# Softmax row sums on TensorE: 32-row output blocks, a DMA on the way back, and no VectorE pre-sum for the first query tile

**Profile.** How to read it: one execution, slowest core, us unless ns; L and a number is a source line. 1 busy time by engine, 2 the same in 40 slices (tenths; PEclk the granted TensorE clock), 3 DMA queues, 4 the chain that set the end, 5 groups by cost and what they waited for, 6 DMA issues and landing times.

```text
span 519.2 us, 8312 instructions
## 1 busy us (share of the span) xinstructions
PE 501.3 (97%) x2944; PEld 383.7 (74%) x2944; DVE 433.8 (84%) x882; ACT 230.9 (44%) x361; POOL 115.4 (22%) x114
## 2 busy tenths in 40 slices
PE   6999999998989999999999999999999999999995
PEld 5798998988756656656666666666588788999995
DVE  6289899899978989999898989897833579899986
ACT  4444544445565443435435444534302564545441
POOL 5333367451430000000000000000161133335310
PEclk9889999999999999999999999999999999999999
DMA  8932111000000000000000000000220001111002
GB/s 249 418 114 56 47 40 41 0 1 2 1 0 1 0 3 0 1 0 2 0 1 1 0 2 1 1 1 0 81 82 1 0 21 50 54 40 40 0 0 83
DMA packets 9248, 18.67 MB, mean 36 GB/s; under 512 B 1280, under 2 KB 3328, under 8 KB 9088
## 3 DMA queue, kind: packets, MB, share of 16 engines
q1 hardware_dynamic: 8928, 18.22, 10.6%
q10 hardware_dynamic: 288, 0.02, 0.0%
HBM read 17.20 MB, written 1.05 MB: 35 GB/s over the span
## 4 chain that ended last, share of the span: by engine, by line
PE 87%; DVE 8%; ACT 1%; issue 1%; DMA 1%; SPq 1%; DVEq 0%; ACTq 0%
PE ps L242 21%; PE ps L243 18%; PE ps L244 18%; PE ps L599 12%; PE ps L714 5%; PE ps L621 5%; DVE x L1003 3%; PE ps L566 3%; DVE m_lo L1009 2%; PE ps L569 1%; DMA w_raw<-in_ffn 1%; PE ps L545 1%; PE ps L497 1%; PE ps L454 1%; SPq L278 1%
## 5 line engine op out<-in xcount | busy, mean ns | idle before, releaser
L841 ACT ACTIVATE pr<-ps 128x1024 f32<-128x1024 f32 (+1 forms) x96 | 77.4, 813 | 109.8 <-PE ps L244 109.1
L1003 DVE SCALAR_TENSOR_TENSOR x<-ps,g_now,x 128x256 f32<-128x256 f32 x256 | 105.8, 474 | 15.0 <-PE ps L244 14.0
L315 POOL TENSOR_TENSOR w_hi<-w_raw,ones 128x512 fp32r<-128x512 f32 x35 | 37.2, 1063 | 322.1 <-DMA w_raw<-in_ffn 222.0
L242 PE MATMUL ps<-w_hi,m_hi 128*128 128x256 f32 x288 | 82.3, 286 | 4.5 <-DVE m_lo L1009 4.5
L244 PE MATMUL ps<-w_hi,m_lo 128*128 128x256 f32 x288 | 81.8, 284 | 0.0
L243 PE MATMUL ps<-w_lo,m_hi 128*128 128x256 f32 x288 | 81.8, 284 | 0.0
L1009 DVE TENSOR_TENSOR m_lo<-mm,m_hi 128x512 fp32r<-128x512 f32 x72 | 65.9, 915 | 9.7 <-ACT m_hi L767 8.9
L599 PE MATMUL ps<-pr,vv 128*64 128x512 f32 (+3 forms) x384 | 71.6, 493 | 0.9 <-DVE pr L1132 0.9
L767 ACT CAST m_hi<-mm 128x512 fp32r<-128x512 f32 x72 | 44.8, 622 | 55.1 <-PE ps L244 54.9
L761 ACT ACTIVATE mm<-ps 128x512 f32<-128x512 f32 x72 | 43.1, 599 | 53.3 <-PE ps L244 49.4
L242 PEld LDWEIGHTS ps<-w_hi,m_hi 128*128 128x128 f32 x288 | 55.4, 193 | 9.9 <-issue 4.1
(11 more groups left out here) (130 smaller groups left out, 873.2 us busy)
## 6 DMA issues: line engine op xcount, KB each, us to landing
w_raw<-in_ffn SPq DMA_DIRECT2D x36, 256.0 KB, 2.6
wo<-in_wo SPq DMA_DIRECT2D x1, 2048.0 KB, 13.3
x<-in_x SPq DMA_DIRECT2D x8, 128.0 KB, 2.6
out<-x SPq DMA_DIRECT2D x8, 128.0 KB, 1.9
uq<-in_uq SPq DMA_DIRECT2D x1, 512.0 KB, 6.2
uk<-in_uk SPq DMA_DIRECT2D x1, 512.0 KB, 7.0
qr<-in_qr SPq DMA_DIRECT2D x1, 512.0 KB, 7.8
qs<-in_qs SPq DMA_DIRECT2D x1, 512.0 KB, 8.4
```

What stands on the lines that cost most here:

```text
L242: nc.tensor.matmul(o, ah, bh, start=start, stop=False, skip_group_check=True)
L841: nc.scalar.activation(pr[:, g % NPB, :, 0:w], ps[g % 2][:, :, 0:w], ACT.Exp, scale=SCALE).then_inc(exp_done, 1)
L1003: nc.vector.scalar_tensor_tensor(out=x[:, t, :], in0=unit_out(half if j is None else m, b), scalar=0.5 if j is None else g_now[:, t, j:j + 1],
```

**Starting point.**

- time, median of 3 runs: 517.03 us (516.92 to 518.91)
- the profiled execution's own time: 520.97 us
- its span: 519.2 us
- TensorE matmul busy: 501.3 us, 97%
- VectorE busy: 433.8 us, 84%
- ScalarE busy: 230.9 us, 44%
- mean granted TensorE clock: 0.992 of full speed
- chain that ended last: PE 87%, DVE 8%, others 5%

**Task.**

```python
scores = jnp.einsum('bhqd,bhkd->bhqk', q, k)          # 16 heads, 1024 x 1024
scores = jnp.clip(scores, -80.0, 80.0)
scores = jnp.where(causal[None, None], scores, -jnp.inf)
weights = jax.nn.softmax(scores / jnp.sqrt(jnp.float32(d_qk)), axis=-1)
attn = jnp.einsum('bhqk,bhkd->bhqd', weights, v)
out = attn.transpose(0, 2, 1, 3).reshape(B, S, H * D_H) @ W_O.T
```

**Change tried.** The sums of 15 of the 16 query tiles of a head (all but the second tile of the last pair) are computed in four blocks of 32 PSUM rows (two heads by two alternating sets of 32-query blocks) rather than in two blocks of 64 rows: twice as many matmuls, each over half the columns with 32 columns of ones. The first tile's four steps are each summed on TensorE; `p_acc` holds only the second tile's. The turn is half as wide, the inverse is made for these halves in `rz_part`, and 8 small DMAs per tile spread it to the rows of `rzT`. The turn back and the multiplication come later: those of the first tile in round 0 of the next pair, those of the second in round 3.

```diff
-ACC = (range(KB), range(KB, 2 * KB + 1))
-NA = sum(len(steps) - 1 for steps in ACC)
+ACC = range(KB, 2 * KB + 1)
+NA = len(ACC) - 1
+KR = HALF // BT // 2
+QUARTER_COPIES = [(h, a, to) for h in range(2) for a in range(2) for to in range(2)]
-SUMS_BEFORE = {2: ["acc0"], 5: ["acc1", 9]}
-SUMS_AFTER = {1: ["first"]}
+SUMS_BEFORE = {2: [2, 3], 5: ["acc", 9]}
+SUMS_AFTER = {1: [0, 1]}
...
+def in_quarters(z):
+
+    return z < 2 * NP - 1
+
+
+def turned(z):
+
+    return 16 * len(QUARTER_COPIES) * z if in_quarters(z - 1) else 16 * len(QUARTER_COPIES) * (z - 1) + 1
...
+            for z in range(2 * NP - 1):
+                sp.wait_ge(rz_part_ready, z + 1)
+                if z > 0:
+                    sp.wait_ge(rzb_ready, z)
+                for h, a, to in QUARTER_COPIES:
+                    r, to = h * DL + a * BT, h * DL + to * BT
+                    sp.dma_start(rzT[to:to + BT, a * KR:(a + 1) * KR], rz_part[r:r + BT, :]).then_inc(rzT_ready, 16)
...
+                    quarters = in_quarters(2 * p + (k not in range(KB)))
                     for h in range(2):
-                        if k in ("acc0", "acc1"):
-                            v = p_acc[:, h, q0:q0 + w]
+                        v = p_acc[:, h, :] if k == "acc" else pr[:, (NS * p + k) % NPB, h, 0:w]
+                        if quarters:
+                            v = v.rearrange("p (k a b) -> p a k b", a=2, b=BT)
+                            for a in range(2):
+                                r = h * DL + a * BT
+                                o = ps[2][r:r + BT, 1, q0 // 2:(q0 + w) // 2].rearrange("p (k b) -> p k b", b=BT)
+                                ins = nc.tensor.matmul(o, ones[:, 0:BT], v[:, a], start=first, stop=last,
+                                                       skip_group_check=True)
                         else:
-                            v = pr[:, (0 if k == "first" else NS * p + k) % NPB, h, 0:w]
-                        ins = nc.tensor.matmul(ps[2][h * DL:(h + 1) * DL, 1, q0:q0 + w], ones[:], v, start=first,
-                                               stop=last, skip_group_check=True)
+                            ins = nc.tensor.matmul(ps[2][h * DL:(h + 1) * DL, 1, q0:q0 + w], ones[:], v, start=first,
+                                                   stop=last, skip_group_check=True)
...
                 def invert(z):
                     ve.wait_ge(zT_ready, z + 1)
-                    nc.vector.reciprocal(rzT[:], zT[:, :, 0]).then_inc(rzT_ready, 1)
+                    if in_quarters(z):
+                        if z > 0:
+                            ve.wait_ge(rzT_ready, turned(z))
+                        nc.vector.reciprocal(rz_part[:], zT[:, 0:KR, 0]).then_inc(rz_part_ready, 1)
+                    else:
+                        ve.wait_ge(rzT_ready, turned(z))
+                        nc.vector.reciprocal(rzT[:], zT[:, :, 0]).then_inc(rzT_ready, 1)
...
-                    if i == 0:
-                        accumulate_rows(2 * k + 1)
                     if i == 0 and more:
                         rotate(p + 1, 0)
+                    if i == 0 and p > 0:
+                        turn_back(2 * p - 2)
+                        normalise(2 * p - 2)
                     if i == 1:
-                        accumulate_rows(2 * k)
-                        accumulate_rows(2 * k + 1)
                         if p > 0:
                             turn(2 * p - 1)
...
-                        if p > 0:
-                            turn_back(2 * p - 1)
                     if i == 2:
                         accumulate_rows(2 * k + 1)
...
-                        if p > 0:
-                            normalise(2 * p - 1)
                     if i == 3:
                         accumulate_rows(2 * k)
                         accumulate_rows(2 * k + 1)
+                        if p > 0:
+                            turn_back(2 * p - 1)
+                            normalise(2 * p - 1)
                         turn(2 * p)
...
-                        turn_back(2 * p)
                     if i == 5:
...
-                        normalise(2 * p)
...
+                turn_back(2 * NP - 2)
+                normalise(2 * NP - 2)
                 turn(2 * NP - 1)
                 invert(2 * NP - 1)
                 turn_back(2 * NP - 1)
```

More of the change, by code:

```diff
@@ L51 @@
 NPB = 6
-ACC = (range(KB), range(KB, 2 * KB + 1))
-NA = sum(len(steps) - 1 for steps in ACC)
+ACC = range(KB, 2 * KB + 1)
+NA = len(ACC) - 1
 NG = NS // 2
+KR = HALF // BT // 2
+QUARTER_COPIES = [(h, a, to) for h in range(2) for a in range(2) for to in range(2)]
 UNIT_AT = {0: 0, 1: 1, 3: 2, 5: 3}
-SUMS_BEFORE = {2: ["acc0"], 5: ["acc1", 9]}
-SUMS_AFTER = {1: ["first"]}
+SUMS_BEFORE = {2: [2, 3], 5: ["acc", 9]}
+SUMS_AFTER = {1: [0, 1]}
 SUMS_NEXT = [10, 11]
-SUM_ORDER = ["first", "acc0", "acc1", 9, 10, 11]
+SUM_ORDER = [0, 1, 2, 3, "acc", 9, 10, 11]
 SCALE = 1.0 / float(np.sqrt(np.float32(DH + DR)))
@@ L99, in accumulated @@
 def accumulated(p, s):
-    return NA * p + (max(1, s) if s < KB else s - 1 + (s == KB))
+    return NA * p + max(1, s - KB)
 def build(nc, x_in, router_in, ffn_in, kvq_in, qr_in, qs_in, uq_in, uk_in, uv_in, wo_in, cos_in, sin_in, cosf_in, pick_in, out):
@@ L185, in build @@
         bb = sb("bb", [P, NP, D])
+        rz_part = sb("rz_part", [P, KR])
         rzT = sb("rzT", [P, HALF // BT])
@@ L233, in build @@
         o_taken, o_done = sem("o_taken"), sem("o_done")
-        zT_ready, rzT_ready, rzb_ready = sem("zT_ready"), sem("rzT_ready"), sem("rzb_ready")
+        zT_ready, rz_part_ready, rzT_ready, rzb_ready = (
+            sem("zT_ready"), sem("rz_part_ready"), sem("rzT_ready"), sem("rzb_ready"))
         proj_o, x_attn = sem("proj_o"), sem("x_attn")
@@ L604, in sums @@
                 def sums(p, k):
[L606 to L613, removed]
@@ L614, in sums @@
-                    if k == "acc1":
+                    first, last = k in (0, "acc"), k in (KB - 1, NS - 1)
+                    q0, w = (0, HALF) if k == "acc" else columns(k)
+                    if first and (p > 0 or k == "acc"):
+                        pe.wait_ge(zT_ready, 2 * p + (k == "acc"))
+                    if k == "acc":
                         pe.wait_ge(acc_done, NA * (p + 1))
+                    else:
+                        pe.wait_ge(clip_done, NS * p + k + 1)
+                    quarters = in_quarters(2 * p + (k not in range(KB)))
@@ L832, in expo @@
                         p, s = divmod(g - NPB, NS)
-                        if s in ACC[0] or s in ACC[1]:
+                        if s in ACC:
                             sc.wait_ge(pv_done, g - NPB + 1)
                             sc.wait_ge(acc_done, accumulated(p, s))
-                            if s == 0:
-                                sc.wait_ge(sum_done, summed(p, "first"))
                         else:
@@ L1140, in accumulate_rows @@
                     ve.wait_ge(clip_done, g + 1)
[L1141 to L1144, removed]
+                    v = pr[:, g % NPB, :, :]
+                    if s == KB + 1:
                         if p > 0:
[L1146 to L1150, removed]
-                    else:
-                        ve.wait_ge(acc_done, accumulated(p, s) - 1)
-                        nc.vector.tensor_tensor(to, to, v, ALU.add).then_inc(acc_done, 1)
+                            ve.wait_ge(sum_done, summed(p - 1, "acc"))
+                        nc.vector.tensor_tensor(p_acc[:], pr[:, (g - 1) % NPB, :, :], v, ALU.add).then_inc(acc_done, 1)
+                    else:
+                        ve.wait_ge(acc_done, accumulated(p, s - 1))
+                        nc.vector.tensor_tensor(p_acc[:], p_acc[:], v, ALU.add).then_inc(acc_done, 1)
@@ L1155, in turn @@
                 def turn(z):
                     p, qt = divmod(z, 2)
-                    ve.wait_ge(sum_done, summed(p, "acc0" if qt == 0 else NS - 1))
-                    nc.vector.transpose(zT[:].rearrange("p a b -> p (a b)"), ps[2][:, 1, :]).then_inc(zT_ready, 1)
+                    ve.wait_ge(sum_done, summed(p, KB - 1 if qt == 0 else NS - 1))
+                    w = HALF // 2 if in_quarters(z) else HALF
+                    nc.vector.transpose(zT[:].rearrange("p a b -> p (a b)")[:, 0:w], ps[2][:, 1, 0:w]
+                                        ).then_inc(zT_ready, 1)
@@ L1161, in invert @@
                 def invert(z):
                     ve.wait_ge(zT_ready, z + 1)
-                    nc.vector.reciprocal(rzT[:], zT[:, :, 0]).then_inc(rzT_ready, 1)
-                def turn_back(z):
-                    ve.wait_ge(rzT_ready, z + 1)
-                    nc.vector.transpose(rzb[:], rzT[:].unsqueeze(2).to_broadcast([P, HALF // BT, BT])
-                                        ).then_inc(rzb_ready, 1)
+                    if in_quarters(z):
+                        if z > 0:
+                            ve.wait_ge(rzT_ready, turned(z))
+                        nc.vector.reciprocal(rz_part[:], zT[:, 0:KR, 0]).then_inc(rz_part_ready, 1)
```

(11 more changed lines are left out.)

**Outcome.** The kernel now needs 0.85% more time.

| | before | after |
|---|---|---|
| median of 8 runs each | 517.38 us | 521.74 us |
| ratio to before, 95% interval | | 1.0085 [1.0068, 1.0102] |
| TensorE matmul busy, profiled execution | 501.3 us | 500.2 us |
| VectorE busy, profiled execution | 433.8 us | 416.7 us |

The change makes the kernel slower by 4.4 us (3.5 to 5.3 by the interval). The spans of the two profiled executions, 519.2 and 520.0 us, show little of it: in windows of 13 us TensorE's granted clock fell to 0.87 before and to 0.91 after within the first 40 us, so that the first values matmul of attention starts at 150.92 us before and at 148.52 after, ahead of anything that was changed. So stretches are compared here, not spans.

A forecast was written before the change was run, and what follows sets the result against it. The prediction took TensorE's own work to bound the kernel, with VectorE counting only where it holds TensorE up. Its terms summed as 517.0 - 2.4 - 1.5 + 1.5, about 514.6 us, range 507.5 to 523.0.

The forecast's parts named there:

- half a column's price: Sums of a pair on TensorE: 2560 columns at half of 1.67 ns, 2.1 us, against about 3.2 us before.
- an allowance for short instructions: Sums of a pair on TensorE: 0.4 us added because instructions over 64 or 128 columns miss the full rate.
- One more block size: TensorE in each pair: four places get one more switch of block size, 0.4 us a pair.
- the 2.4 of eight pairs: TensorE's own work in attention: about 0.3 us saved a pair, 2.4 us in eight.
- short holds by VectorE: Inside the values matmuls: VectorE's lighter load wins TensorE 0.2 us a pair, 1.5 us in all.
- The other DMAs: DMAs spreading the inverses before the end of attention: a round or two to land, no time added.
- At the end: Last first-tile inverse: DMAs, turn back and multiplication come before the output projection can start, plus 1.5 us.
- The way to the other side: A pair's 64 short matmuls and loads rate-bound or not four abreast: sums 4.5 us, near 526 us; slower by over 0.5%: 0.28.

**Why the prediction was wrong.**

The prediction was 514.6 us, a gain of 2.4 us; the kernel took 521.74 us, a loss of 4.4. **The main cause is the end of attention: the last first-tile inverse now goes through eight DMAs issued in a row, TensorE stands idle for 3.6 us before the output projection, and its clock then falls. With these eight DMAs and the wait for them left out (the tile then multiplied by an older inverse) the kernel took 515.43 us, beside 517.81 for the kernel before.**

- *Four 32-row blocks run side by side, and a pair's sums cost half a column's price each, plus an allowance for short instructions: about 2.5 us.* Right. They took 2.72 us a pair (10.88 in four pairs), before 3.27. With all sums put back into 64 rows the kernel took 528.19 us.
- *One more block size costs 0.4 us a pair.* Right in kind: the values matmuls grew by 0.26 us a pair. What the other switches cost is inside the 2.72 us and was not separated. With both terms a pair saved 0.28 us; 0.3 was predicted. Over the whole of attention it was 1.5 us and not the 2.4 of eight pairs: the gain lies in the second tile's sums, and the last pair's second tile (one of 16, two for each of eight pairs) keeps its 64 rows, while the first tile's sums, no longer added up by VectorE, cost TensorE 0.5 us (seen in the first pair, 27.19 us against 26.66). The Trainium skill, "TensorEngine Tiling (Array Packing)", Key Properties, says that changing the tiling mode drains TensorE; the trace agrees, with 0.10 us at such a change.
- *TensorE gets back 0.2 us a pair, 1.5 us in all, from short holds by VectorE.* Wrong. With the additions gone but sums in 64 rows, VectorE had 5.9 us less to do in four pairs and the values matmuls took 33.60 us against 33.57. The profile had shown no idle time there; the term had no row behind it. What the additions had spared TensorE came back as its own work instead, 1.29 us a pair with sums in 64 rows.
- *The other DMAs have a round or two to land.* Right. In the middle of attention the time from an inverse to its turn back was 8 to 10 us (186.16 to 194.33, 199.29 to 209.66 us), and the eight DMAs need 4.35 us until the last is issued and 1.74 until it has landed.
- *At the end the DMAs, the turn back and the multiplication add 1.5 us.* This is the step that failed most: the term was mis-sized, 1.5 us against a measured 5.1, of which 3.66 are the later start and 1.44 the clock. No row stood behind the 1.5, and the fall of the clock was in no term. There are eight DMAs on one queue at 0.63 us each, and the inverse was ready at 368.1 us, only some 3 us ahead of the last sums. With four of them issued by ScalarE the gap on TensorE shrank from 4.41 to 2.19 us and the kernel took 517.80 us. With the wait filled by twelve matmuls of the identity the clock stayed up and it took 520.07 us; the wait itself stayed. With 1.5 us here and all else as measured, the kernel would have come out level with the one before (-1.5 + 1.5), not faster: the loss is this term, the missing gain is the short holds and the pairs.
- *The way to the other side: short matmuls bound by instruction rate, near 526 us.* The kernel did end on that side, but not for that reason: a pair's sums took 2.72 us and not 4.5. (By its own figures, 1.3 us more in each of eight pairs, that way leads to 527.4 us.)

The Trainium skill, "DMA: Bandwidth & Descriptors", Issuing engines are not separate DMA queues, says that issuing from several engines saves only the sequencer's time, which is usually small beside the DMA itself. Here it was not small: the last of eight DMAs was issued 4.35 us behind the first, against 1.74 of landing, and two queues saved 2.2 us of VectorE's wait.

Not settled: the traces show 3.6 us of the 4.4 between the two kernels. The profiled executions differ by up to 3.7 us in where attention starts (147.24 to 150.92 us), with the clock of the first 40 us; whether the change has any part in that no run shows. Left untested are an inverse made earlier in VectorE's order, and 32-row sums with the first tile's additions kept on VectorE.

**What to carry to other kernels.**

When a step is made cheaper by a longer way round (here a DMA hop that a round or two of other work hides), look at the last time it is done: there nothing is behind it to hide it, and its whole latency stands in the path. Count small DMAs by the issues on one queue, not by the landing of one; spread them over two queues, or leave the last item in the old form (which was not run here). An idle stretch on TensorE is paid again if its clock falls behind it. And look where work goes that is taken off an engine: VectorE's additions held nobody up, and what replaced them is work of TensorE, which sets the time.

**What the runs showed of the hardware.**

- An issue of a DMA of 32 partitions by 32 bytes, SBUF to SBUF, held SyncE's queue for 0.59 us (0.63 from start to start) and ScalarE's for 0.61 us, once 0.78; from the start of an issue to landing it took 1.7 us.
- fp32 matmuls in 32-column blocks ran four abreast: eight of 256 columns, with eight weight loads, took 0.45 us, 57 ns each, where four of 512 columns in 64-column blocks took 0.91, and sixteen of 128 and 64 columns took 0.47 us with the change of block size behind them. Reading every other 32 columns of the moving operand cost nothing that shows: 0.45 us is half of 0.91.
- After 3.59 us idle on TensorE the granted clock was 0.58 and 0.56 in the next two 2 us windows that held work; after 1.37 us idle it stayed at 1.00.
